# Group norm and 3x3 convolution with residual: end points as four half-width column products, fine halves by accumulating DMA

### What does this kernel compute?

```python
def _L0_conv_ref(x, weight):          # 3x3, padding 1, by FFT
    x_hat = jnp.fft.rfftn(x, s=(LL, LL), axes=(-2, -1))
    w_hat = jnp.fft.rfftn(weight[:, :, ::-1, ::-1], s=(LL, LL), axes=(-2, -1))
    res = jnp.einsum('bihw,oihw->bohw', x_hat, w_hat)
    return jnp.fft.irfftn(res, s=(LL, LL), axes=(-2, -1))[:, :, pad:, pad:]

def _gn(v, G=32, eps=1e-5):
    m = jnp.mean(g, axis=(2, 3, 4), keepdims=True)
    s = jnp.var(g, axis=(2, 3, 4), keepdims=True)
    return ((g - m) / jnp.sqrt(s + eps)).reshape(v.shape)

x = x + _L0_conv_ref(_gn(x), L0_conv_weight)
```

### Which lines change?

Pairs A and B keep their matmuls. The end points 0 and 5 are transformed along the columns as well: each pair of output columns comes from four half-width products instead of three full-width taps, so an end point and output chunk takes 24 matmuls of 256 columns (`end_terms`) where it took 18 of 504 or 512. The "inner" two products are written first, ScalarE keeps them with sign (`keep_inner`), and the "outer" two are accumulated on top; VectorE combines the two in `gather_ends`. VectorE makes the end rows and their column differences and sums in `rows_end`. v_lo is no longer a VectorE subtraction: ScalarE writes minus the rounded rows into v_lo, and GpSimd issues a DMA that adds the f32 rows to it in SBUF (`minus_high`, `lo_added`). Rows now go through two buffers (`item`) that are free once ScalarE's copy and the DMA have both read them (`set_free`). The adding into x is done for both output chunks at once (`add_a`, `add_b`). The order of work of all engines is new; rows of the next half's pair A are made before pair A's second gather, and sums, squares and normalisation of the next image are placed anew. Image 0 has an order of its own ("late").

```diff
+    A, B, E0, E5 = range(4)
+    PAIR_BANKS = (((0, 1), (2, 3)), ((4, 5), (0, 1)))
+    END_BANKS = ((2, 3), (4, 5))
+    N_U = 10
...
+        item = sb("item", [P, 2, CT * 2 * W], f32)
+        v_hi = sb("v_hi", [P, 4, CT * 2 * W], f16)
+        v_lo = sb("v_lo", [P, 4, CT * 2 * W], f16)
+        u_hi = sb("u_hi", [P, 4, UCOL], f16)
+        u_lo = sb("u_lo", [P, 4, UCOL], f16)
+        ue_hi = sb("ue_hi", [P, 2, 4, TAP], f16)
+        ue_lo = sb("ue_lo", [P, 2, 4, TAP], f16)
...
+            for n in range(8 * IMAGES):
+                pool.wait_ge(nhi_ready, n + 1)
+                pool.dma_start(v_lo[:, item_kind(n), :], item[:, n % 2, :],
+                               accum_op=ALU.add).then_inc(lo_added[item_kind(n)], 16)
...
+            def minus_high(u, k):
+                n = 4 * u + k
+                free = (pair_done, 4 * u + 2 * k - 2) if k < E0 else (end_done, 4 * u)
+                wait_all(act, (rows_ready, n + 1), free)
+                nc.scalar.activation(v_lo[:, k, :], item[:, k % 2, :], ACT.Copy,
+                                     scale=-1.0).then_inc(nhi_ready, 1)
+            def high(u, k):
+                nc.scalar.activation(v_hi[:, k, :], item[:, k % 2, :], ACT.Copy).then_inc(hi_ready, 1)
...
+            def keep_inner(u, c, summed=0):
+                b0 = END_BANKS[c][0]
+                m = prod[:, b0:b0 + 2, :].rearrange("p j (s n) -> p j s n", s=2)
+                f = kept(c)[:, :, :].rearrange("p j (s n) -> p j s n", s=2)
+                wait_all(act, (inner_done, 2 * u + c + 1), (sums_ready, summed),
+                         (pair_read, 4 * u + 3) if c == 0 else (x_done, 2 * u))
+                nc.scalar.activation(f[:, :, 0, :], m[:, :, 1, :], ACT.Copy, scale=unsc[:, 2, c:c + 1])
+                nc.scalar.activation(f[:, :, 1, :], m[:, :, 0, :], ACT.Copy,
+                                     scale=unsc[:, 0, c:c + 1]).then_inc(inner_kept, 1)
...
+            def unit(i, par, h, last=False, late=False):
+                u = 2 * i + h
+                stats = not last and not late
+                ahead = not (last and h == 1)
+                behind = late and h == 1
+                if h == 0 and stats:
+                    add_up(i + 1, 1 - par, 0, 0, 2 * u)
+                copy_first(u, A, 0)
+                minus_high(u, E0)
+                if h == 1 and stats:
+                    root_up(i + 1)
+                high(u, E0)
+                if h == 0 and stats:
+                    add_up(i + 1, 1 - par, 0, 1, 2 * u)
+                if behind:
+                    square_up(i + 1, 1 - par, 0)
+                minus_high(u, E5)
+                copy_first(u, A, 1)
+                if h == 1 and stats:
+                    norm_edges(i + 1, 0)
+                    norm_rows(i + 1, 1 - par, 0, 0)
+                high(u, E5)
+                if h == 1 and stats:
+                    norm_rows(i + 1, 1 - par, 0, 1)
+                if h == 0 and stats:
+                    add_up(i + 1, 1 - par, 1, 0, 2 * u)
+                if behind:
+                    square_up(i + 1, 1 - par, 1)
+                copy_first(u, B, 0)
+                if ahead and not behind:
+                    minus_high(u + 1, A)
+                    high(u + 1, A)
+                if h == 0 and stats:
+                    add_up(i + 1, 1 - par, 1, 1, 2 * u)
+                copy_first(u, B, 1)
+                keep_inner(u, 0)
+                if behind:
+                    root_up(i + 1)
+                if ahead and not behind:
+                    minus_high(u + 1, B)
+                keep_inner(u, 1, 4 * (i + 2) if h == 0 and stats else 0)
+                if ahead and not behind:
+                    high(u + 1, B)
+                if behind:
+                    normalise(i + 1, 1 - par, 0)
+                    minus_high(u + 1, A)
+                    high(u + 1, A)
+                    minus_high(u + 1, B)
+                    high(u + 1, B)
+                if h == 0 and late:
+                    for hh in range(2):
+                        for c in range(CH):
+                            add_up(i + 1, 1 - par, hh, c, 2 * u + 2)
+                if h == 0 and stats:
+                    square_up(i + 1, 1 - par, 0)
+                    square_up(i + 1, 1 - par, 1)
+                if h == 1 and not last:
...
+            def end_terms(l, c, q, half, opens, closes):
+                hi, lo = (v[:, E0 + l, :].rearrange("p (q c n) -> p q c n", q=4, c=CH) for v in (v_hi, v_lo))
+                bank = prod[:, END_BANKS[c][l], half * NCOL:(half + 1) * NCOL]
+                n = 0
+                for ci in range(CH):
+                    col = ci * C + c * P
+                    for w, v in ((ue_hi, hi), (ue_hi, lo), (ue_lo, hi)):
+                        ins = nc.tensor.matmul(bank, w[:, l, q, col:col + P], v[:, q, ci, :],
+                                               start=(opens and n == 0),
+                                               stop=(closes and n == 3 * CH - 1), skip_group_check=True)
+                        n += 1
+                return ins
+            def inner(u, first_unit=False):
+                if first_unit:
+                    pe.wait_ge(u_ready, N_U)
+                for c in range(CH):
+                    wait_all(pe, (pair_read, 4 * u + 2 + c))
+                    for l in range(2):
+                        if c == 0:
+                            wait_all(pe, (hi_ready, 4 * u + E0 + l + 1), (lo_added[E0 + l], 16 * u + 16))
+                        end_terms(l, c, 2, 0, True, False)
+                        ins = end_terms(l, c, 3, 1, False, False)
+                    ins.then_inc(inner_done, 1)
+            def outer(u):
+                for c in range(CH):
+                    pe.wait_ge(inner_kept, 2 * u + c + 1)
+                    for l in range(2):
+                        end_terms(l, c, 0, 0, False, True)
+                        ins = end_terms(l, c, 1, 1, False, True)
+                        ins.then_inc(end_done, 1)
...
+            def unit(i, h, last=False, late=False):
+                u = 2 * i + h
+                first_unit = late and h == 0
+                stats = not last and not late
+                pair(u, A, 0, first_unit)
+                if h == 1 and stats:
+                    group_var(i + 1)
+                if h == 1 and late:
+                    group_mean(i + 1)
+                pair(u, A, 1)
+                pair(u, B, 0, first_unit)
+                pair(u, B, 1)
+                if h == 1 and late:
+                    group_var(i + 1)
+                inner(u, first_unit)
+                if h == 0 and stats:
+                    group_mean(i + 1)
+                outer(u)
...
+            def set_free(u, k):
+                n, before = 4 * u + k, (k + 2) % 4
+                wait_all(dve, (hi_ready, n - 1), (lo_added[before], 16 * u if k < E0 else 16 * u + 16))
+            def rows_a(u):
+                set_free(u, A)
+                wait_all(dve, (norm_ready, u + 1))
+                v = item[:, A % 2, :].rearrange("p (c t m) -> p c t m", c=CH, t=TILES)
+                for c in range(CH):
+                    tiles = xn[:, c, 1:1 + HALF, :].rearrange("p (t r) w -> p t (r w)", r=4)
+                    lower, upper = tiles[:, :, 0:2 * W], tiles[:, :, 2 * W:4 * W]
+                    ins = nc.vector.scalar_tensor_tensor(v[:, c], lower, -4.0, upper, ALU.mult, ALU.add)
+                ins.then_inc(pq_ready, 1)
+                pq = item[:, A % 2, :].rearrange("p (n j w) -> p n j w", j=2, w=W)
+                dve.wait_ge(pq_ready, u + 1)
+                nc.vector.tensor_tensor(pq[:, :, 0, :], pq[:, :, 1, :], pq[:, :, 0, :],
+                                        ALU.add).then_inc(sum_ready, 1)
+                dve.wait_ge(sum_ready, u + 1)
+                nc.vector.scalar_tensor_tensor(pq[:, :, 1, :], pq[:, :, 1, :], 2.0, pq[:, :, 0, :], ALU.mult,
+                                               ALU.subtract).then_inc(rows_ready, 1)
...
+            def rows_b(u):
+                wait_all(dve, (rows_ready, 4 * u), (norm_ready, u + 1))
+                flat = diff[:, :, :, :, :].rearrange("p c t r w -> p c (t r) w")
+                nc.vector.tensor_tensor(flat[:, :, :, 1:W + 1], xn[:, :, 2:HALF + 2, :], xn[:, :, 0:HALF, :],
+                                        ALU.subtract).then_inc(diff_ready, 1)
+                set_free(u, B)
+                v = item[:, B % 2, :].rearrange("p (n j w) -> p n j w", j=2, w=W)
+                d1, d2 = dif[:, :, 1, 1:W + 1], dif[:, :, 2, 1:W + 1]
+                dve.wait_ge(diff_ready, u + 1)
+                nc.vector.scalar_tensor_tensor(v[:, :, 0, :], d1, 2.0, d2, ALU.mult, ALU.add)
+                nc.vector.scalar_tensor_tensor(v[:, :, 1, :], d1, -2.0, d2, ALU.mult,
+                                               ALU.add).then_inc(rows_ready, 1)
+            def rows_end(u, l):
+                k, r = E0 + l, 3 * l
```

(232 more changed lines are left out.)

209 lines of the change are left out of this document (72 added, 137 removed).

### What did one profiled run look like?

The page is one execution under the profiler, slowest core; times in us unless marked ns, Lnnn a source line. Parts: engine busy times, 40 slices in busy tenths (PEclk is TensorE's granted clock), DMA queues, the critical chain, the costliest instruction groups (busy, mean ns, idle before and its releaser), DMA issues.

```text
span 3054.3 us, 35859 instructions
## 1 busy us (share of the span) xinstructions
PE 3005.8 (98%) x13988; PEld 1374.1 (45%) x13988; DVE 2475.6 (81%) x2081; ACT 1394.3 (46%) x1160; POOL 1.7 (0%) x10
## 2 busy tenths in 40 slices
PE   4999999999999999999999999999999999999999
PEld 2444444444444444444444444444444444444444
DVE  8878878788887788787888877887878878778876
ACT  5454444544444544445444445444454444554441
POOL 0000000000000000000000000000000000000000
PEclk7999999999999999999999999999999999999999
DMA  3122122122121221222222212212122122122111
GB/s 139 71 97 110 69 96 99 65 110 100 65 110 69 96 110 69 96 84 80 110 84 80 110 64 101 110 64 101 74 91 110 73 92 108 57 110 108 57 55 55
DMA packets 37168, 271.02 MB, mean 89 GB/s; under 512 B 4128, under 2 KB 4128, under 8 KB 4128
## 3 DMA queue, kind: packets, MB, share of 16 engines
q1 hardware_dynamic: 37152, 270.81, 23.0%
HBM read 136.58 MB, written 134.22 MB: 89 GB/s over the span
## 4 chain that ended last, share of the span: by engine, by line
PE 98%; DVE 1%; ACT 1%; DMA 0%; issue 0%; DVEq 0%; SPq 0%
PE prod L333 98%; ACT junk L212 0%; DMA xbuf<-in_L_conv_weight_dram 0%; ACT xn L234 0%; PE stat L342 0%; PE stat L347 0%; DVE xbuf L536 0%; DVE wmax L521 0%; DVE w_row L549 0%; PE prod L369 0%; DVE v_lo L463 0%; DVE diff L436 0%; ACT v_hi L245 0%; DVE sumdiff L549 0%; DVE u_lo L541 0%; DVE xbuf L553 0%
## 5 line engine op out<-in xcount | busy, mean ns | idle before, releaser
L333 PE MATMUL prod<-v_hi,u_hi 128*128 128x504 f16 (+1 forms) x4608 | 1750.4, 380 | 17.7 <-DVE v_lo L463 17.7
L333 PE MATMUL prod<-v_hi,u_lo 128*128 128x504 f16 (+1 forms) x4608 | 1750.4, 380 | 0.0
L333 PE MATMUL prod<-v_lo,u_hi 128*128 128x504 f16 (+1 forms) x4608 | 1750.4, 380 | 0.0
L333 PEld LDWEIGHTS prod<-v_hi,u_hi 128*128 128x128 f16 x4608 | 456.3, 99 | 555.8 <-issue 18.9
L245 ACT ACTIVATE v_hi<-vrow 128x2048 f16<-128x2048 f32 x192 | 366.3, 1908 | 735.7 <-DVE vrow L452 536.5
L333 PEld LDWEIGHTS prod<-v_hi,u_lo 128*128 128x128 f16 x4608 | 451.1, 98 | 545.6 <-issue 1.4
L333 PEld LDWEIGHTS prod<-v_lo,u_hi 128*128 128x128 f16 x4608 | 451.1, 98 | 538.0 <-issue 1.1
L480 DVE SCALAR_TENSOR_TENSOR sumdiff<-prod,unsc,first 128x512 f32<-128x512 f32 x256 | 191.7, 749 | 492.1 <-ACT first L260 276.3
L463 DVE TENSOR_TENSOR v_lo<-vrow,v_hi 128x2048 f16<-128x2048 f32 x192 | 439.1, 2287 | 41.7 <-ACT v_hi L245 41.7
L258 ACT ACTIVATE first<-prod,unsc 128x512 f32<-128x512 f32 x256 | 174.7, 682 | 645.8 <-PE prod L333 645.8
L487 DVE TENSOR_TENSOR xbuf<-xbuf,sumdiff 128x2048 f32<-128x2048 f32 x128 | 293.3, 2292 | 4.4
(11 more groups left out here) (56 smaller groups left out, 629.3 us busy)
## 6 DMA issues: line engine op xcount, KB each, us to landing
xbuf<-in_x_dram SPq DMA_DIRECT2D x128, 1024.0 KB, 6.4
out_dram<-xbuf SPq DMA_DIRECT2D x128, 1024.0 KB, 3.9
xbuf<-in_L_conv_weight_dram SPq DMA_DIRECT2D x2, 1152.0 KB, 6.3
```

The lines of the kernel that those rows point to most:

```text
L333: ins = nc.tensor.matmul(bank[:, :, o0:o1], u[:, j, col:col + P], v[:, k, :, b, ci, o0 + kw - 1:o1 + kw - 1], start=(n == 0), stop=(n == 3 ...
```

### What were the times without the change?

| | before |
|---|---|
| median of 3 runs | 3055.5 us (3055.39 to 3055.66) |
| span of the profiled execution | 3054.3 us |
| TensorE matmul busy | 3005.8 us (98%), 13988 matmuls |
| VectorE busy | 2475.6 us (81%) |
| ScalarE busy | 1394.3 us (46%) |
| GpSimd busy | 1.7 us |
| DMA | 23.0% of 16 engines, 89 GB/s |
| chain that ended last | PE 98%, DVE 1%, ACT 1% |

### What was predicted before the run?

TensorE at 42.0 us a half, with VectorE's in-order program as second bound and its waits, was to give 44 us a half: 64 x 44 = 2816, plus 60 outside, plus about 20 for image 0, 2896 us; predicted 2895, range 2770 to 3080.

### Did it help?

Run time went up by 3.1%.

The changed kernel takes 3151.5 us (median; 3148.3 to 3152.2) against 3055.6 us of the kernel before in the same session: ratio 1.031, interval 1.030 to 1.033. It is 96 us slower.

The account below looks back on a forecast made before the run.

Parts of the forecast that it names:

- TensorE's share of the work: Matmuls of a half: 72 end-point matmuls (15.6 us) go, 96 half-width ones at 112 ns (10.8 us) come; 42.0 us a half.
- VectorE's work: VectorE's busy time a half: from 38 us, less three 2.29 us subtractions, plus end-point work, to near 41 us.
- The column differences and sums of the end rows: Added VectorE work a half on the end rows; the forecast put their column sums at about 4.7 us.
- the gather of the end products: VectorE's wider end gather, forecast to add 2 to 3 us a half.
- smaller pieces: Remaining VectorE additions a half, given no size of their own, within the estimate of near 41 us.
- VectorE's wait for the buffer of end point 0's rows: Before the next pair A's rows: copy 1.9 us, accumulating DMA 7 to 9 us with issue; wait 2 to 5 us a half.
- a way to slower: Accumulating DMA of 12 us or more holds VectorE over 7 us a half: 48.5 us, 3184 us; slower given 0.20.
- Outside the halves: Time outside the 64 halves: about 60 us, plus about 20 us for image 0's serial order.

### Why was the prediction wrong?

The changed kernel takes 3151.5 us; the forecast was 2895 us.

**TensorE's share of the work was forecast rightly.** The forecast was 96 half-width matmuls at 112 ns and a half of 42.0 us for TensorE. In the changed kernel they start 109 ns apart, the full ones 217 ns, so 144 x 217 + 96 x 109 ns is 41.7 us. With pair A's rows moved behind the second gather the kernel runs at 41.9 us a half. The Trainium skill, "TensorE: Matmul & The Clock Gate", section "Back-to-back issue gap", gives 262 cycles for 256 columns, which is 109 ns at 2.4 GHz, in the table to its formula for an isolated matmul; the trace agrees. The weight load of 98 ns (median) hides behind each.

**VectorE's work was over-counted by a little.** The forecast was 41 us a half; it is 38 to 39 us. The column differences and sums of the end rows cost 4.7 us, as forecast (twice 1.15 + 0.60 + 0.60 us by the starts), and the gather of the end products went from 2.7 to 4.8 us, also as forecast; the excess lay in what the forecast called smaller pieces. This was no obstacle: with the rows moved, VectorE is busy 38 us of 41.9.

**The step that failed is VectorE's wait for the buffer of end point 0's rows: its mechanism was named, and its size was put too low.** The forecast let VectorE wait 2 to 5 us a half there, behind a copy of 1.9 us and a DMA of 7 to 9 us with issue. It waits 7.0 to 8.2 us, 7.6 us on average. The accumulating DMA takes 11.3 and 10.5 us from issue to landing in two neighbouring halves, where two 1024 KB loads of x are moving beside it, and 5.7 us where they are not. From complete rows at 1529.4 us to free buffer at 1542.9 us are 13.5 us, with 5.5 us of VectorE's program to fill them, where the forecast had some 6. With the loads cut to 64 of 2048 elements each the wait was 2.5 us, inside the forecast range, and the kernel took 3016.5 us (one run): the forecast priced the DMA by itself and left out its neighbours. These 135 us are about half of the 256 us by which it missed.

**A second hold at the same place was missing from the sum.** In one half of each image the rows belong to the next image, and VectorE waits for ScalarE to normalise them: scale and shift ready at 1583.8 us, last row at 1591.8 us, a stand of 8.1 us, since two normalising activations of 2.1 us, a copy of 1.9 us and smaller ones stand between. The buffer was free at 1589.8 us, 6.0 us into this stand, so the normalisation added some 2 us to what the DMA alone would have cost there, and it keeps the whole 8.1 us when the DMA is out of the way. Giving end point 0's rows a buffer of their own took away the first hold and left this one: 3010.5 us.

**So the main cause of the 96 us loss is the place of the next pair A's rows in VectorE's order,** ahead of 5.9 us of work (second gather, adding) that could have filled the stand. That work was not all ready when the stand began: the copy by ScalarE that the second gather reads ended 2.5 us into the stand in the one half and 1.4 us in the other (at 1537.4 and 1585.2 us), and 5.9 us of work fit behind it almost wholly. TensorE's saving of 4.9 us a half was there (46.8 to 41.9), but VectorE's 38.4 us of work, some 8 us of stand and 1.7 us of other waits make 48.0 us a half on average. Moving the rows behind that work, and nothing else, gives 2783.8 us against 3151.5, and 8.9% under the kernel before.

The forecast had named a way to slower, with a chance of 0.20: a DMA of 12 us or more that holds VectorE for over 7 us a half, 48.5 us a half and 3184 us. The time came close to it, in part by luck: the DMA took 11.3 and 10.5 us, and alone would have held VectorE some 7.6 us in the one half and 6.0 us in the other; the rest of the second stand is ScalarE's normalisation, which the forecast did not have. Both could be seen in the code: the loads follow a half's stores, which is just when end point 0's rows of the next half are made, and the normalisation's place in ScalarE's order stands in the diff.

**The clock's share was not measured by itself.** TensorE pauses 3.9 us in most halves, and about 3 us of matmuls at 1.2 GHz follow; 14 of them start 213 instead of 109 ns apart, which is an estimate of 1.5 us lost. With ScalarE keeping the inner products before it makes the next copies, this pause went and the kernel took 3093.3 us, 58 us less; but the mean granted clock stayed at 0.95, since TensorE paused elsewhere, and VectorE's stand went on unchanged. With pair A's rows moved, TensorE has no pause in these halves and its granted clock there is 1.00: the low clock came with the pauses, and was not the main cause.

**Outside the halves** the forecast was 60 us plus 20 for image 0. With the rows moved, the span of 2781.8 us less 64 x 41.94 leaves 98 us; 80 was near.

### What carries over to other kernels?

Where a second engine is 80% full and works in a fixed order, check for each wait what work behind it is ready or soon will be: here moving one call past 5.9 us of such work was worth 368 us of 3151, more than TensorE's whole saving of some 310 us. Price a DMA by the moment of its issue, with the transfers that run beside it, not by a median. And list all releasers of an instruction: with one of two holds gone, the time fell by 141 us, less than half of what the move of the call gave.

### What did the runs show of the hardware?

- An SBUF-to-SBUF DMA that adds 1024 KB of f32 to 512 KB of f16 lands 5.7 us after its issue when little runs beside it, with 0.85 us of GpSimd for the issue, and 10.5 or 11.3 us after it when it is issued about 3 us after the first and beside the second of two 1024 KB loads. The next such DMA, 5.6 us later, lands after 8.5 or 9.5 us. The first of these two loads landed after 5.8 or 5.9 us and the second after 8.4 or 9.1 us; the median of all loads was 7.2 us, and 6.4 us in the kernel before, whose two loads were issued further apart.
- The issue of a DMA by GpSimd while VectorE worked did not lengthen VectorE's operation: the 1056-element operation that ran during the issue at 1531.60 us took 1.25 us, and the same one at 1525.64 us, with no issue beside it, 1.25 us.
- 256-column f16 matmuls with a new weight each start 109 ns apart, and 213 ns apart for about 3 us after a pause of 3.9 us; the first matmuls behind the pause still start 109 ns apart, and the spacing doubles a little over 1 us later.
